# Graph attention layer on eight cores: first tiles by halves, W in pieces, one product on GpSimd, comparisons and own rows moved

### What does this kernel compute?

```python
h = max(layernorm(x), 0)                               # x is 4096 x 1024
seq = (h @ W_seq).reshape(4096, 16, 64)
a = einsum(seq, a1); b = einsum(seq, a2)               # one number per row and head
scores = leaky_relu(a[i] + b[j], 0.2) + (1 - adj[i, j]) * -65500
hidden = softmax(scores, over j) @ seq, per head       # 4096 x 1024
out = x + elu(hidden @ W_out + b_out)
```

### Which lines change?

- Tile 0 of x is loaded, gets its statistics and is normalised in two halves; x tile 1 is loaded ahead of W, and W comes in five pieces (`FIRST_KS`) instead of two. The 32 warming transposes become 16 and, behind tile 0's transposes, 6 more.
- The transposes of tiles 1, 2 and 3 stand inside the products of tiles 0, 1 and 2 (`TURN_INSIDE`: before product group 2, 6 and 3) instead of behind or ahead of them. For tiles below 8, ScalarE takes the high parts ahead of the next norm. Tiles 5 and 6 get scales of their own (`SCALES`), and the statistics of some tiles are made at other items (`SPREAD`).
- The product of `take_b0` goes to GpSimd (`multiply_b0`) for the first 15 pairs of tiles; VectorE sums two items later (`B0_AT`). GpSimd's order now mixes these with `make_adj`; adj's loads, W's second chunk and the split of it move by some items (`ADJ_AT`, `W_AT`).
- In pass 0 units 0, 1, 2 and 4 are compared (before 0, 1, 2), from item 16 (before 14); the load of the first a row (`arow`) goes from item 13 to 14, its store from 12 to 11.
- m1 gets two more slots from unit 52 on, in head 4's place of seq_x. Units 55, 56 and 57 are compared at items 120, 122 and 124 (before 125, 131, 132), 58 and 59 at 132 and 133 (133 and 134), 63 at 139 (138).
- The own rows of x for the residual are loaded into adjT as the masks of the last head release it (`load_own`), and prepared on VectorE by two at the last unit and by two behind the last `finish`; before, all four at the start of the tail.
- TensorE's wait for the last y stands before `project_out(0, ..)` instead of before `project_out(1, ..)`. The last head pair is transposed before the last two of tile 2's seven output steps. The last output tile is made in pieces of 512, 256 and 256 columns instead of two of 512.

The plan, the start and the end, cut:

```diff
+M1_MORE, MORE_FROM = 2, 52
-WARMING = 32
+WARMING, WARMING_ON = 16, 6
+FIRST_KS = ((0, 1), (1, 2), (2, 4), (4, 6), (6, 8))
+TURN_INSIDE = {0: 2, 1: 6, 2: 3}
+HI_FIRST = 8
...
+def m1_slot(u):
+    if u < MORE_FROM:
+        return u % M1_SLOTS
+    n = (u - MORE_FROM) % (M1_SLOTS + M1_MORE)
+    return M1_SLOTS + n if n < M1_MORE else (MORE_FROM + n - M1_MORE) % M1_SLOTS
...
+FIRST_COMPARED = {0: range(16, 24), 1: range(18, 26), 2: [28 + j // 2 for j in range(BLK)], 4: (24, 25, 26, 26, 27, 27, 28, 30)}
+FIRST_COMPARED[3] = [T + 2] * BLK
+LATE_COMPARED = {52: 118, 55: 120, 53: 121, 56: 122, 57: 124, 54: 130, 58: 132, 59: 133, 60: 135, 61: 136, 62: 137, 63: 139}
...
                 def load_own(t):
-                    if t < 2:
-                        sp.wait_ge(prod_made, products_of(NP - 2))
-                    else:
-                        sp.wait_ge(y_done, (NP - 1) * T)
+                    sp.wait_ge(m1_made, UNITS - NB + t + 1)
...
-                load_x(0)
-                load_w(0)
-                load_w(1)
+                sp.dma_start(x_in[:, 0, 0:D // 2], x[0:P, 0:D // 2]).then_inc(x_begun, 16)
+                sp.dma_start(x_in[:, 0, D // 2:D], x[0:P, D // 2:D]).then_inc(x_loaded[0], 16)
+                load_x(1)
...
+                def multiply_b0(i):
+                    n, ts = len(B0[i]), slice(B0[i][0], B0[i][-1] + 1)
+                    pool.wait_ge(y0_taken, B0[i][-1] + 1)
+                    if i:
+                        pool.wait_ge(b0_taken, i)
+                    pool.tensor_tensor(b_prod[:, :, 0:n], seq_x[:, :, ts, 0:DH],
+                                       a12[:, 1:2, :].unsqueeze(2).to_broadcast([P, CH[0], n, DH]), ALU.mult).then_inc(b_prod_made, 1)
...
                     for k in range(K):
+                        if TURN_INSIDE.get(q) == k:
+                            turn(q + 1, 0)
+                            turn(q + 1, 1)
...
                 for k in range(K - 1):
+                    if k == K - 3:
+                        turn_pair(K - 1, 0).then_inc(hid_turned, 1)
+                        turn_pair(K - 1, 1).then_inc(hid_turned, 1)
                     project_out(2, k)
-                turn_pair(K - 1, 0).then_inc(hid_turned, 1)
-                turn_pair(K - 1, 1).then_inc(hid_turned, 1)
...
-                    if n == TAIL:
-                        for t in (2, 3, 0, 1):
-                            dve.wait_ge(own_loaded[t], 16)
-                            dve.tensor_scalar(own[t], own[t], -1.0, 1.0 / Y_UNSCALE, ALU.add, ALU.mult).then_inc(own_made, 1)
+                    if u == UNITS - 1:
+                        for t in range(2):
+                            take_own(t)
...
                 finish(K - 1)
+                for t in range(2, IT):
+                    take_own(t)
```

More of the change, by code:

```diff
@@ L204, in arow_at @@
     for h in range(H):
[L205 to L208, removed]
+        stored_at = max(n for n, c in STORE_A_AT.items() if c == CHUNK[h])
+        free = max(compared_at[u] for u in range(NB * (h - 2), NB * (h - 1))) if h >= AROW_SLOTS else 0
+        found.setdefault(max(free + 3, stored_at + (2 if CHUNK[h] else 3)) if h != 1 else T // 2 + 2, []).append(h)
     return found
@@ L617, in turn_pair, with project_out @@
                     return i
-                def project_out(t, k, halves=range(D // BANK)):
+                def project_out(piece, k):
+                    t, c0, c1 = PIECES[piece]
                     pe.wait_ge(wlo_made, K * NP + k + 1)
@@ L622, in project_out @@
                     left = hidT[k][:, :, t * P:(t + 1) * P]
-                    for n in halves:
-                        w = wo[k][:, :, n * BANK:(n + 1) * BANK]
-                        o = o_ps[t][:, n, :]
+                    for n, c in enumerate(range(c0, c1, BANK)):
+                        cols = slice(c, min(c + BANK, c1))
+                        w = wo[k][:, :, cols]
+                        o = o_of(piece)[:, n, :]
                         if k == 0:
@@ L670, in _ @@
                         c, t = divmod(q, T)
-                        if 0 < q and q + 1 < T:
+                        if q not in TURN_INSIDE and q + 1 < T:
                             turn(q + 1, 0)
@@ L819, in _ @@
                 root(0)
[L820 removed]
+                norm(0, slice(0, D // 2))
+                norm(0, slice(D // 2, D))
+                take_hi(0, 0)
                 split_hi(0, 0)
+                take_hi(0, 1)
+                root(1)
                 split_hi(0, 1)
+                norm(1)
                 split_hi(0, 2)
[L824 to L826 removed]
+                split_hi(0, 3)
+                take_hi(1, 0)
+                split_hi(0, 4)
+                take_hi(1, 1)
+                for k in range(5, K):
                     split_hi(0, k)
[L828 to L830 removed]
                 before = None
@@ L845, in _ @@
                         if q == 0:
+                            take_y0(0)
                             root(2)
-                        if q + 2 < T:
-                            norm(q + 2)
-                        if q + 1 < T:
+                            norm(2)
+                            root(3)
+                        elif q < HI_FIRST:
                             for p in range(2):
                                 take_hi(q + 1, p)
+                            norm(q + 2)
+                        else:
+                            if q + 2 < T:
+                                norm(q + 2)
+                            if q + 1 < T:
+                                for p in range(2):
+                                    take_hi(q + 1, p)
                         for i in ROOTS.get(q, ()):
@@ L1130, in _ @@
                 spread(0)
-                for k in range(3):
-                    split_lo(0, k)
-                for n in range(2):
-                    take_lo(0, n)
-                for k in range(3, 5):
-                    split_lo(0, k)
-                spread(1)
+                spread(1, at_once=False)
+                take_lo(0, 0)
+                split_lo(0, 0)
+                scales(1)
+                take_lo(0, 1)
+                for k in range(1, 4):
+                    split_lo(0, k)
+                take_lo(1, 0)
+                split_lo(0, 4)
+                take_lo(1, 1)
                 for k in range(5, K):
```

182 lines of the change are left out of this document (99 added, 83 removed).

### What does the profiler show before the change?

One profiled execution on the slowest core, in us unless ns is written; L12 is line 12 of the kernel. 1 busy time (PEld: TensorE's weight loads), 2 busy tenths in 40 slices (PEclk: granted clock), 3 DMA queues, 4 the chain that ended last, 5 costly groups with the idle time before them and its releaser, 6 DMA issues.

```text
span 704.9 us, 18750 instructions; the slowest of 8 cores (699.3 to 704.9 us)
## 1 busy us (share of the span) xinstructions
PE 676.3 (96%) x7716; PEld 581.3 (82%) x7716; DVE 544.2 (77%) x1091; ACT 520.1 (74%) x908; POOL 48.0 (7%) x30
## 2 busy tenths in 40 slices
PE   6889989999998999999999999999999999998997
PEld 5556656666897999999999999999999999677842
DVE  6699888997688788798458999754988775788725
ACT  4465656678699898989649998971998854699714
POOL 0123334230000000000000000000000000000000
PEclk9999999999999999999999999999999999999999
DMA  8899888972432232222333344361485575000002
GB/s 249 275 297 284 270 272 302 229 272 120 136 135 78 89 115 98 102 96 93 118 120 109 119 164 138 119 222 54 149 270 181 190 200 181 17 1 2 2 1 119
DMA packets 29642, 105.57 MB, mean 150 GB/s; under 512 B 3301, under 2 KB 3301, under 8 KB 29430
## 3 DMA queue, kind: packets, MB, share of 16 engines
q1 hardware_dynamic: 29558, 104.38, 45.5%
HBM read 85.46 MB, written 18.91 MB: 148 GB/s over the span
## 4 chain that ended last, share of the span: by engine, by line
PE 39%; issue 19%; ACT 10%; DVE 6%; POOLq 0%; POOL 0%; DVEq 0%; ACTq 0%
PE acc L648 19%; ACT m L780 8%; PE yb L573 5%; PE yb L574 5%; PE yb L575 5%; ACT vals L799 2%; DVE prod L1064 1%; PE acc L631 1%; PE acc L633 1%; PE acc L632 1%; DVE vals L1072 1%; DVE m L1037 1%; DVE a_prod L1000 0%; DVE m L1045 0%; PE acc L630 0%
## 5 line engine op out<-in xcount | busy, mean ns | idle before, releaser
L780 ACT ACTIVATE m<-arow,bs 128x512 int8<-128x512 f32 x512 | 321.6, 709 | 22.9 <-PE acc L648 11.6
L648 PE MATMUL acc<-vals,m 128*128 128x130 f16 x4096 | 253.2, 221 | 7.3 <-DVE vals L1072 4.3
L648 PEld LDWEIGHTS acc<-vals,m 128*128 128x128 fp8e4 x4096 | 246.7, 98 | 10.1 <-DVE vals L1072 5.0
L573 PE MATMUL yb<-wy,hT 128*128 128x260 f16 (+1 forms) x512 | 133.6, 261 | 1.5 <-DVE bs L970 1.4
L575 PE MATMUL yb<-wy,hT 128*128 128x260 f16 (+1 forms) x512 | 133.1, 260 | 0.0
L574 PE MATMUL yb<-wy,hT 128*128 128x260 f16 (+1 forms) x512 | 132.9, 260 | 0.0
L573 PE MATMUL yb<-wx,hT 128*128 128x195 f16 (+1 forms) x416 | 117.0, 281 | 6.6 <-DVE hT L935 4.4
L574 PE MATMUL yb<-wx,hT 128*128 128x195 f16 (+1 forms) x416 | 117.0, 281 | 0.0
L575 PE MATMUL yb<-wx,hT 128*128 128x195 f16 (+1 forms) x416 | 116.9, 281 | 0.0
L799 ACT ACTIVATE vals<-prod 128x520 f16<-128x520 f32 x128 | 75.2, 639 | 34.8 <-DVE prod L1064 20.6
L1072 DVE SCALAR_TENSOR_TENSOR vals<-vals,prod 128x520 f16<-128x520 f16 x128 | 83.5, 694 | 13.8 <-ACT vals L799 13.8
(11 more groups left out here) (186 smaller groups left out, 803.2 us busy)
## 6 DMA issues: line engine op xcount, KB each, us to landing
hT<-hT_by_tile SPq DMA_DIRECT2D x87, 512.0 KB, 3.6
seq_y<-x SPq DMA_DIRECT2D x32, 512.0 KB, 8.7
hT_by_tile<-hT SPq DMA_DIRECT2D x20, 512.0 KB, 5.1
m<-adj SPq DMA_DIRECT2D x12, 512.0 KB, 8.8
arow<-a_by_head SPq DMA_DIRECT2D x16, 256.0 KB, 3.9
wst<-w_out SPq DMA_DIRECT2D x8, 512.0 KB, 6.5
hT_by_tile<-prod SPq DMA_DIRECT2D x6, 512.0 KB, 6.4
hT_by_tile<-hid SPq DMA_DIRECT2D x6, 512.0 KB, 6.8
```

What stands on the lines that cost most here:

```text
L573: pe.matmul(y, left[:, 0, k, :], hi[:, k, c0:c1], start=k == 0, stop=False)
L648: i = pe.matmul(acc[:, it, m * 2 * DC:(m + 1) * 2 * DC], mask[:, j, it * P:(it + 1) * P], vals[:, u % V_SLOTS, j, m].rearrange("p x d -> p ...
L780: i = act.activation(m1[:, u % M1_SLOTS, j, :].bitcast(I8), arow[:, h % AROW_SLOTS, :], ACT.Sign, bias=bs[:, h, b * BLK + j:b * BLK + j + 1])
```

### How long did it take before?

| | before |
|---|---|
| time, median of 3 runs (range) | 704.48 us (704.13 to 704.63) |
| profiled execution | 706.74 us |
| its span, slowest core (0) | 704.9 us |
| spans of the 8 cores | 699.3 to 704.9 us |
| busy in the span: PE, PEld | 676.3 us (96%), 581.3 us (82%) |
| DVE, ACT, POOL | 544.2 us (77%), 520.1 us (74%), 48.0 us (7%) |
| DMA moved | 105.57 MB |

### What was expected?

TensorE is busy nearly everywhere, so gains lie in five places where other engines are late, plus half-clock stretches. Terms sum to -20.3 (core 0: 684.6); slowest core 684.9 plus 1.8 gives 686.5 to 686.7, forecast 686.5, own range 683.5 to 689.

### Did it help?

New time over old: 0.9744, so faster.

The changed kernel takes **686.36 us** (median of 4 runs, 685.87 to 686.66) where the kernel before took 704.31 on the same chip (4 runs, 704.07 to 704.63). The ratio is 0.9744, 95% interval 0.9727 to 0.9761. The profiled execution lasted 686.49 us.

The account below looks back on a forecast made before the run.

Parts of the forecast that it names:

- First tiles: Start until tile 6: earlier statistics, transposes and splits bring tile 6's products from 51.07 to near 45.5; -5.5 us.
- Rest of pass 0: Behind tile 6: later first comparison removes the waits near tile 16 (2.1) and half clock (1.7), less 0.3; -3.5 us.
- First head of pass 1: Unit 4 compared in pass 0 frees ScalarE; TensorE's wait for head 0's accumulators (2.4) and half clock (1.7) go; -4.1 us.
- Tail: Behind the last projection: 7 units compared instead of 9, own rows off VectorE's start; waits remain at units 58, 59; -5.0 us.
- Last stage: At the end: earlier transposes of the last pair save 1.4, the smaller last piece 0.8; -2.2 us.
- its five places: Where TensorE waits for another engine: first tiles, tile 16 of pass 0, first head of pass 1, tail, last stage.
- (a): First tiles do not move up; ScalarE's root waits and saturated DMAs set tiles 3 to 6; 690.5 us, chance 0.14.
- (b): The tail stays bound by ScalarE and VectorE, leaving -2 of its term; 689.5 us, chance 0.13.
- (f): The change does not do what it says; a new wait of the same size replaces the old; 704, chance 0.02.
- (d): All waits go, those of units 58 and 59 and tile 5 too; 682.5 us, chance 0.10.
- (c): GpSimd hinders VectorE: 15 products each lengthen an operation by 0.7, pass 0 keeps its waits; 690 us, chance 0.06.
- (e): GpSimd becomes pass 0's pace if a product takes over 6.2 us; slower from 7.6, 711 at 8; chance 0.03.

Follow-up runs that it names:

- the fastest version: Changed kernel with unit 59 compared one item later (134 for 133) and tile 6's statistics one tile later (item 3 for 2): 682.82 us, ratio 0.9691.
- the price of four: Changed kernel with GpSimd making chunk 0's b product four times, same output: ratio 1.0059, 708.5 us, +22 to the changed kernel.
- the runs with doubled products: Changed kernel with GpSimd making chunk 0's b product twice: 690.22 us; the same with the last of the 15 made once: 687.70 us.

### Where the prediction held and where it failed, point by point

The forecast was 686.5, the result 686.36. Its terms, each against what was measured on core 0:

- **First tiles, -5.5.** On core 0 tile 6 came 5.4 earlier (45.71; predicted 45.5), tile 2 at 24.55 (23.9), the first product at 11.56 (about 11). The wait at tile 5 was sized at 1.6 and is 1.13 start to start; that it hangs on root(6) in front of norm(5) is shown by the run that moves tile 6's statistics and loses it. The hand-followed order missed two waits for DMAs, x tile 1 (1.81) and the first piece of W (1.47), and the half clock at 13.5. That core 0 fits in spite of them is luck: on the seven other cores, without the half clock, tile 6 starts at 44.1 to 45.1, which is 6.0 to 7.0 earlier than before. So the hand-followed order was about 1 us too long somewhere; where is not shown.
- **Rest of pass 0, -3.5.** From tile 6 to the last product of pass 0 took 126.65 us before and 122.83 now, 3.8 less, the far bound. No bracket at tile 16. The fourth unit's share of the 0.3 that was counted against it is not there: from tile 5's transposes to the last product of pass 0 it is 133.3 us with that unit compared in pass 0 and without it. On the seven other cores, which took 122.8 to 123.9 before, the term is -0.1 to 1.1 us of gain. Of its parts, the product on GpSimd was undone (0.8, where the prediction has it pay nothing by itself) and, with the next term, the fourth unit; moving the comparison behind the arrival of the a row was not undone alone. The size of the product was wrong: 2.5 taken, 1.77 measured. The prediction's estimate by the Trainium skill (GPSIMD Engine Reference, section 4.1, Engine selection), 1.8, agrees with the trace.
- **First head of pass 1, -4.1.** Undone: +4.4, with the old wait and the old half clock.
- **Tail, -5.0.** 73.3 became 68.5, 4.8 less, with the two waits that were foreseen, 1.8 and 0.5 start to start. VectorE was named as the next limit at unit 58; the run that moves one comparison shows that ScalarE stood behind it: VectorE was late since it had waited for ScalarE's values, and without that wait both of TensorE's are gone. So "VectorE is next" was right as a place and incomplete as a cause. The slots with their order are 3.1 of the term; the own rows and the wait for the last y were not tried apart.
- **Last stage, -2.2.** -2.1 in the trace (32.5 to 30.4 us behind the last attention product), +2.0 when undone.

Core 5, the other core that the prediction works out, came 17.7 down for 17.4, but from terms of 6.6, 1.1, 3.0, 4.8 and 2.2 for 5.5, 0.6, 4.1, 5.0 and 2.2. Errors of about 1 us cancelled; that the forecast lies within 0.2 us is luck in part, and the terms are good to about 1 us.

The prediction also takes its five places for all there are. Four more waits of TensorE, in passes 2 and 3, stood in the kernel before (378.70, 387.31, 398.44 and 502.19, together 3.3 us) and stand in the changed one (365.42, 374.02, 385.15 and the 488.90 above, 3.6). No edit touched them, and they are in the fastest version too.

Of the rivals, (a), (b) and (f) are out by the milestones. (d), the waits of units 58 and 59 and of tile 5 gone, was put at 682.5; it took two edits more and measured 682.8, with the four waits just named still there. (c) was half right: GpSimd does hinder VectorE, and on core 5 5.7 of 13.4 us came back as longer operations (11 of 14 were supposed), but the waits of pass 0 did not return.

**The step that failed**, besides the time of the 15 products that was put at nothing, is the cover in (e) and in the part on pass 0: "up to 6.2 fits" for a product, and harm only from 7.6 on. Twice 1.77 is 3.5, and cost 3.8 us. The 6.2 is what one product has on average between two scalings; the last product has no next scaling and no spare tiles, only a reader that comes at once. The second of the last two products took 2.14 us and VectorE waited 1.70 for it, so the one at the end of the pass had some 0.4 of cover. For the same reason the price of four was 22 and not 15 x (7.1 - 6.2) = 13.5, as (e) has it, or at most 12, as the run's own expectation has it. On core 5, 9.1 of its 20.4 us are lost along the pass, another 9.1 as the wait at its end, and the rest behind it, where TensorE first works at half clock. It changed nothing in the forecast, because the real product is short enough.

### What carries over to other kernels?

Size the cover of work moved to a slower engine at its last piece, not at the mean one: where a pass ends, the reader comes at once and everything behind hangs on it. When an engine waits at two places for the engine that feeds it, look one step further up for an item that can stand one place later; here moving one comparison and one set of statistics gave 3.6 us for two numbers in a table. A part of a change undone alone can leave a mixture worse than either kernel at that place, as the old order with the new loads, so a cost found by undoing can be too high. And two traces are compared from a common milestone on: the start times of one variance, 66.33 and 66.39, look equal and are 0.65 us apart when counted from tile 5's transposes.

### What did the runs show of the hardware?

Some of VectorE's operations with SBUF operands alone became much longer while GpSimd was at work, small ones and those with one input among them. In the changed kernel (the source lines above) the variance of 128 x 2 elements takes 168 ns at the median and up to 1018, the product of W's rows with a (128 x 256) up to 1199 (425 on the mean before), the mask operation of 128 x 1024 uint32 694 and up to 2198. Two places of core 0's timeline, each with GpSimd's row in front:

```profile
81.94 2.77 POOL L572 TENSOR_SCALAR adjT<-m 128x1024 uint8<-128x1024 f32 x1
...
83.98 0.75 DVE L987 TENSOR_SCALAR var<-mv 128x2 f32<-128x2 f32 x1
...
163.59 2.66 POOL L586 TENSOR_TENSOR ex<-seq_x,a 128x768 f32<-128x768 f32 x1 [4.20 <-DVE bs L1058]
...
164.61 2.20 DVE L1113 TENSOR_SCALAR m<-m 128x1024 uint32<-128x1024 uint32 x1
```

The first ends at 84.73, 0.02 behind GpSimd's end at 84.71; in the second both are slowed, GpSimd's product by 0.84 over its median too. The same variance at 66.39, inside another scaling, took 0.20: the overlap alone does not make it long, and what does is open. Operations that read PSUM (the low parts, 678 to 692 ns over the whole of pass 0) did not change, nor did two with SBUF operands alone, the statistics (682 ns) and the sums of b (0.95 us at most). The Trainium skill (GPSIMD Engine Reference, section 8, Key points) says that the two engines share SBUF interfaces and contend when VectorE has two SBUF inputs or a 2-port mode; the rows agree for W's product (two inputs). The variance and the mask operation have one input; in which mode they ran, no row shows. On the path such an operation costs TensorE 0.65 us of waiting, as in the runs with doubled products.
